# Loading the patches of tile 1 with the embedding weights, and summing a tile's experts in two accumulators

### What does this kernel compute?

```python
x = einsum('bnf,df->bnd', patches, W_lin) + b_lin            # F = 768, D = 256
h = concat([cls_tok, class_token, x]) + positions            # 38 tokens per image
a = layernorm(h)
Q, K, V = a @ Wq.T + bq, a @ Wk.T + bk, a @ Wv.T + bv        # one head of 128
h = h + softmax(causal(Q @ K.T) * 128**-0.5) @ V @ Wo.T + bo
b = layernorm(h)
g = softmax(b @ gate_w + gate_b)
w = g * (g >= 0.1);  w = w / w.sum()
h = h + sum(w[:, e:e+1] * (b @ expert_w[e] + expert_b[e]) for e in range(8))
```

### What does the change do?

The pieces of `wl` carry the patches of both raw tiles, a chunk row growing from 376 to 488 columns, and the transfer `load_x.1` is gone. TensorE takes each piece for tile 0 and then for tile 1 (`embed_raw0`, `embed_raw1`), and runs 16 warm-up matmuls instead of 13. Each tile has two accumulators: the even experts (and 7) start from `h2`, experts 1, 3 and 5 from the bias, which ScalarE copies from PSUM; one `merge` adds the two before expert 6. All the orders and the homes of the PSUM banks are laid anew. The matmuls, q and k among them, keep their number, shapes and types.

```diff
-WL_WIDE = D + 120
+WL_WIDE = D + RAW_TILES * OWN + 4
...
 ORDER = {
     "sync": (
-        "load_wl.0 load_wl.2 load_x.1 load_x.2 load_wqkv.0 load_x.3 load_late.0 load_x.4 load_onehot.0 "
-        "load_eb.0 load_ew.0 load_ew.1 load_ew.2 load_ew.3 load_ew.4"),
+        "load_wl.0 load_wl.2 load_x.2 load_wqkv.0 load_x.3 load_late.0 load_x.4 load_onehot.0 load_eb.0 "
+        "load_ew.0 load_ew.1 load_ew.2 load_ew.3 load_ew.4"),
     "tensor": (
...
-        "warm_up.10 warm_up.11 warm_up.12 embed_raw.0 embed_raw.1 embed_raw.2 embed_raw.3 embed_add.0 "
-        "embed_raw.4 embed_hi.0 embed_add.1 embed_hi.1 embed_lo.0 turn1.0 embed_lo.1 "
...
+        "warm_up.10 warm_up.11 warm_up.12 warm_up.13 warm_up.14 warm_up.15 embed_raw0.0 embed_raw1.0 "
+        "embed_raw0.1 embed_raw1.1 embed_raw0.2 embed_raw1.2 embed_raw0.3 embed_hi.0 embed_add.0 embed_hi.1 "
+        "embed_raw1.3 embed_add.1 bvo.0 embed_hi.2 embed_lo.0 embed_lo.1 turn1.0 embed_add.2 embed_lo.2 qk.0 "
...
     "vector": (
...
-        "logits.3 add_y.7 pick.3 add_y.8 start_acc.2 add_y.9 logits.4 add_y.10 add_y.11 pick.4 add_y.12 "
-        "start_acc.3 add_y.13 add_y.14 add_y.15 add_y.16 add_y.17 add_y.18 start_acc.4 add_y.19 add_y.20 "
-        "add_y.21 add_y.22 add_y.23 add_y.24 add_y.25"),
...
+        "add_y.25 add_y.26 add_y.27 add_y.28 add_y.29 merge.3 add_y.30 add_y.31 add_y.32 add_y.33 add_y.34 "
+        "add_y.35 add_y.36 add_y.37 merge.4 add_y.38 add_y.39"),
...
-        acc = sb("acc", [P, TILES, D])
+        acc = sb("acc", [P, 2, TILES, D])
...
+                elif stage == "start_acc":
+                    n = SLOTS_OF[i]
+                    act.wait_ge(biased, i + 1)
+                    nc.scalar.copy(acc[0:n, 1, i, :], bank_of("bias", i)[0:n, 0:D]).then_inc(acc_ready, 1)
...
-                elif stage == "start_acc":
-                    n = SLOTS_OF[i]
-                    dve.wait_ge(biased, i + 1)
-                    nc.vector.tensor_tensor(acc[0:n, i, :], bank_of("bias", i)[0:n, 0:D], h2[0:n, i, :],
-                                            ALU.add).then_inc(acc_ready, 1)
+                elif stage == "merge":
+
+                    n = SLOTS_OF[i]
+                    dve.wait_ge(y_added, EXPERTS * i + 6)
+                    nc.vector.tensor_tensor(acc[0:n, 0, i, :], acc[0:n, 0, i, :], acc[0:n, 1, i, :],
+                                            ALU.add).then_inc(merged, 1)
                 elif stage == "add_y":
...
+                    chain = e % 2 if e < 6 else 0
+                    before = acc[0:n, chain, t, :]
+                    if e == 0:
                         dve.wait_ge(gated_done, t + 1)
                         dve.wait_ge(weights_ready, t + 1)
-                        dve.wait_ge(acc_ready, t + 1)
+                        dve.wait_ge(h2_ready, t + 1)
+                        before = h2[0:n, t, :]
                     else:
...
+                        dve.wait_ge(y_done, y - t)
+                        if e == 1:
+                            dve.wait_ge(acc_ready, t + 1)
+                        elif e == 6:
+                            dve.wait_ge(merged, t + 1)
+                        else:
+                            dve.wait_ge(y_added, i if e == 7 else i - 1)
+                    nc.vector.scalar_tensor_tensor(
+                        out=acc[0:n, chain, t, :], in0=bank_of("y", y)[0:n, at:at + D], scalar=weights[0:n, t, e:e + 1],
+                        in1=before, op0=ALU.mult, op1=ALU.add).then_inc(y_added, 1)
...
-                elif stage == "embed_raw":
-
-                    t, cut = divmod(i, len(WL_CUTS))
-                    b = take_bank("embed", t) if cut == 0 else bank_of("embed", t)
-                    pe.wait_ge(x_in[1] if t else wl_in[cut], 16)
-                    c0, chunks = (0, FC) if t else WL_CUTS[cut]
-                    xs = x_tile(x_raw, 1) if t else wl_raw[:, :, D:D + OWN]
+                elif stage in ("embed_raw0", "embed_raw1"):
+
+                    t = int(stage[-1])
+                    b = take_bank("embed", t) if i == 0 else bank_of("embed", t)
+                    pe.wait_ge(wl_in[i], 16)
+                    c0, chunks = WL_CUTS[i]
                     for c in range(c0, c0 + chunks):
-                        nc.tensor.matmul(b[0:OWN, 0:D], xs[:, c, :], wl_raw[:, c, 0:D], start=c == 0, stop=False)
+                        nc.tensor.matmul(b[0:OWN, 0:D], wl_raw[:, c, D + t * OWN:D + (t + 1) * OWN],
+                                         wl_raw[:, c, 0:D], start=c == 0, stop=False)
```

More of the change, by code:

```diff
@@ L76 @@
     "sync": (
-        "load_wl.0 load_wl.2 load_x.1 load_x.2 load_wqkv.0 load_x.3 load_late.0 load_x.4 load_onehot.0 "
-        "load_eb.0 load_ew.0 load_ew.1 load_ew.2 load_ew.3 load_ew.4"),
+        "load_wl.0 load_wl.2 load_x.2 load_wqkv.0 load_x.3 load_late.0 load_x.4 load_onehot.0 load_eb.0 "
+        "load_ew.0 load_ew.1 load_ew.2 load_ew.3 load_ew.4"),
     "tensor": (
         "warm_up.0 warm_up.1 warm_up.2 warm_up.3 warm_up.4 warm_up.5 warm_up.6 warm_up.7 warm_up.8 warm_up.9 "
[13 rows of a table removed]
-    "scalar": (
[8 rows of a table removed]
-    "vector": (
[10 rows of a table removed]
[13 rows of a table added]
+    "scalar": (
[8 rows of a table added]
+    "vector": (
[11 rows of a table added]
     "gpsimd": (
-        "wl_lo.0 rstd1.0 x_lo.1 rstd1.1 rstd1.2 ew_lo.5 rstd1.3 ew_lo.10 ew_lo.7 rstd1.4 rstd2.0 ew_lo.1 "
-        "ew_lo.8 ew_lo.14 rstd2.1 ew_lo.6 weights.0 rstd2.2 rstd2.3 weights.1 rstd2.4 weights.2 weights.3 "
-        "weights.4"),
+        "wl_lo.1 rstd1.0 rstd1.1 ew_lo.0 rstd1.2 rstd1.3 ew_lo.12 ew_lo.4 rstd1.4 rstd2.0 ew_lo.11 ew_lo.10 "
+        "rstd2.1 weights.0 weights.1 rstd2.2 rstd2.3 rstd2.4 weights.2 weights.3 weights.4"),
 }
 BANK_USE = (
[9 rows of a table removed]
[8 rows of a table added]
 )
@@ L168, in build @@
         wl_lo = sb("wl_lo", [P, FC, D], F32R)
-        x_raw = sb("x_raw", [P, FC * (SLOTS - OWN)])
+        x_raw = sb("x_raw", [P, FC * (SLOTS - START[RAW_TILES])])
         x_hi = sb("x_hi", [P, FC * (SLOTS - START[RAW_TILES])], F32R)
@@ L234, in x_tile @@
         def x_tile(buf, t):
-            at = FC * (START[t] - START[1 if buf is x_raw else RAW_TILES])
+            at = FC * (START[t] - START[RAW_TILES])
             return buf[:, at:at + FC * SLOTS_OF[t]].rearrange("p (c n) -> p c n", c=FC)
@@ L289, in build @@
         biased, acc_ready, y_done, y_added = sem("biased"), sem("acc_ready"), sem("y_done"), sem("y_added")
+        merged = sem("merged")
         split_of = {"wl_hi": (wl_part, wl_raw, wl_hi), "x_hi": (x_part, x_raw, x_hi),
@@ L318, in loads @@
             elif stage == "load_x":
-                at, n = FC * (START[i] - OWN), FC * SLOTS_OF[i]
+                at, n = FC * (START[i] - START[RAW_TILES]), FC * SLOTS_OF[i]
                 engine.dma_start(x_raw[:, at:at + n], x_t[:, at:at + n]).then_inc(x_in[i], 16)
@@ L343, in _ @@
                 n = SLOTS_OF[t]
-                sp.dma_start(out[START[t]:START[t] + n, :], acc[0:n, t, :]).then_inc(out_stored, 16)
+                sp.dma_start(out[START[t]:START[t] + n, :], acc[0:n, 0, t, :]).then_inc(out_stored, 16)
             sp.wait_ge(out_stored, 16 * TILES)
@@ L589, in _ @@
                 elif stage == "add_y":
-                    t, es = Y_OF[i]
+                    t, e = divmod(i, EXPERTS)
                     n = SLOTS_OF[t]
-                    first = EXPERTS if es[0] == 0 else 0
-                    if first:
+                    y, (_, es) = next((y, use) for y, use in enumerate(Y_OF) if use[0] == t and e in use[1])
+                    at = es.index(e) * D + (EXPERTS if es[0] == 0 else 0)
+                    chain = e % 2 if e < 6 else 0
+                    before = acc[0:n, chain, t, :]
@@ L594, in _ @@
+                    if e == 0:
                         dve.wait_ge(gated_done, t + 1)
                         dve.wait_ge(weights_ready, t + 1)
-                        dve.wait_ge(acc_ready, t + 1)
-                    else:
[L598 to L605, removed]
+                        dve.wait_ge(h2_ready, t + 1)
+                        before = h2[0:n, t, :]
+                    else:
+                        dve.wait_ge(y_done, y - t)
[5 more added lines that the diff above has]
+                            dve.wait_ge(y_added, i if e == 7 else i - 1)
@@ L800 @@
     cols = cols.reshape(FC, P, SLOTS).transpose(1, 0, 2)
-    x_t = np.concatenate([cols[:, :, START[t]:START[t] + SLOTS_OF[t]].reshape(P, -1) for t in range(1, TILES)], axis=1)
+    x_t = np.concatenate([cols[:, :, START[t]:START[t] + SLOTS_OF[t]].reshape(P, -1) for t in range(RAW_TILES, TILES)], axis=1)
     w_and_x = np.zeros((P, FC, WL_WIDE), f32)
     w_and_x[:, :, 0:D] = a["L0_tok_W_lin"].T.reshape(FC, P, D).transpose(1, 0, 2)
-    w_and_x[:, :, D:D + OWN] = cols[:, :, 0:OWN]
+    w_and_x[:, :, D:D + RAW_TILES * OWN] = cols[:, :, 0:RAW_TILES * OWN]
     gate_w = a["L0_ffn_gate_w"].reshape(DC, P, EXPERTS)
```

### What does the profiler show before the change?

How to read it: one execution, slowest core, us unless ns; L and a number is a source line. 1 busy time by engine, 2 the same in 40 slices (tenths; PEclk the granted TensorE clock), 3 DMA queues, 4 the chain that set the end, 5 groups by cost and what they waited for, 6 DMA issues and landing times.

```text
span 66.2 us, 1275 instructions
## 1 busy us (share of the span) xinstructions
PE 60.9 (92%) x388; PEld 52.3 (79%) x388; DVE 48.8 (74%) x150; ACT 28.5 (43%) x97; POOL 26.6 (40%) x67
## 2 busy tenths in 40 slices
PE   5995689999999999999999999999999999999930
PEld 4644368999999999998678888888888887887920
DVE  0019495659999696897926899869969988899860
ACT  0382273097786789999560283271413101000000
POOL 4022009436646469919081658704572360000000
PEclk9999999999999999999999999999999999999997
DMA  0999999999700000000000000002000200102002
GB/s 0 265 405 355 367 398 394 299 410 404 280 0 0 10 0 0 10 0 0 10 0 0 0 0 0 0 1 70 0 5 4 67 10 15 64 0 79 0 0 79
DMA packets 3300, 6.62 MB, mean 100 GB/s; under 512 B 354, under 2 KB 1630, under 8 KB 3294
## 3 DMA queue, kind: packets, MB, share of 16 engines
q1 hardware_dynamic: 2745, 5.74, 24.3%
q10 hardware_dynamic: 549, 0.80, 3.5%
HBM read 5.92 MB, written 0.63 MB: 99 GB/s over the span
## 4 chain that ended last, share of the span: by engine, by line
PE 80%; DMA 9%; DVE 5%; ACTq 1%; issue 1%; DVEq 0%
PE bank L621 14%; PE bank L623 13%; PE bank L622 13%; DMA rows<-rows_in 9%; PE bank L691 7%; PE bank L703 4%; PE bank L644 4%; DVE acc L602 4%; PE bank L732 3%; PE bank L657 3%; PE bank L655 3%; PE bank L658 3%; PE bank L727 2%; PE bank L713 2%; PE bank L680 2%; PE bank L739 2%
## 5 line engine op out<-in xcount | busy, mean ns | idle before, releaser
L602 DVE SCALAR_TENSOR_TENSOR acc<-bank,weights,acc 128x256 f32<-128x256 f32 (+1 forms) x40 | 19.1, 482 | 1.6
L621 PE MATMUL bank<-ew_hi,xn_hi 128*128 128x512 f32 (+5 forms) x52 | 18.9, 364 | 0.0
L623 PE MATMUL bank<-ew_hi,xn_lo 128*128 128x512 f32 (+5 forms) x52 | 17.8, 343 | 0.0
L622 PE MATMUL bank<-ew_lo,xn_hi 128*128 128x512 f32 (+5 forms) x52 | 17.8, 343 | 0.0
L621 PEld LDWEIGHTS bank<-ew_hi,xn_hi 128*128 128x128 f32 (+1 forms) x52 | 9.6, 184 | 1.5
L623 PEld LDWEIGHTS bank<-ew_hi,xn_lo 128*128 128x128 f32 (+1 forms) x52 | 9.6, 184 | 1.4
L622 PEld LDWEIGHTS bank<-ew_lo,xn_hi 128*128 128x128 f32 (+1 forms) x52 | 9.6, 184 | 1.0
L375 POOL TENSOR_SCALAR var_eps<-moments 128x1 f32<-128x1 f32 (+1 forms) x10 | 2.8, 276 | 12.3 <-DVE moments L495 12.1
L370 POOL TENSOR_TENSOR ew_lo<-ew_raw,ew_hi 128x256 fp32r<-128x256 f32 (+1 forms) x7 | 5.9, 862 | 1.1 <-ACT ew_hi L408 0.6
L377 POOL TENSOR_TENSOR rstd<-var_eps,minus_half 128x1 f32<-128x1 f32 (+1 forms) x10 | 5.8, 582 | 0.8
L489 DVE TENSOR_TENSOR wl_lo<-wl_raw,wl_hi 128x512 fp32r<-128x512 f32 (+1 forms) x3 | 2.2, 743 | 4.8 <-ACT wl_hi L408 4.7
(11 more groups left out here) (94 smaller groups left out, 123.2 us busy)
## 6 DMA issues: line engine op xcount, KB each, us to landing
ew_raw<-expert_w SPq DMA_DIRECT2D x3, 512.0 KB, 10.0
x_raw<-x_t SPq DMA_DIRECT2D x3, 384.0 KB, 7.5
wqkv_raw<-wqkv_in SPq DMA_DIRECT2D x1, 384.0 KB, 7.1
out<-acc SPq DMA_DIRECT2D x3, 128.0 KB
wl_raw<-w_and_x ACTq DMA_DIRECT2D x1, 376.0 KB, 5.0
wl_raw<-w_and_x SPq DMA_DIRECT2D x1, 376.0 KB, 4.5
x_raw<-x_t SPq DMA_DIRECT2D x1, 342.0 KB, 5.9
late<-late_in SPq DMA_DIRECT2D x1, 317.0 KB, 7.8
```

Of the source, the lines that this page charges most:

```text
L602: nc.vector.scalar_tensor_tensor(out=acc[0:n, t, :], in0=bank_of("y", i)[0:n, first + j * D:first + (j + 1) * D], scalar=weights[0:n, t, e ...
L621: nc.tensor.matmul(out_ap, stat_hi, mov_hi, start=start, stop=False)
L622: nc.tensor.matmul(out_ap, stat_hi, mov_lo, start=False, stop=False)
L623: return nc.tensor.matmul(out_ap, stat_lo, mov_hi, start=False, stop=stop)
```

### How long did it take before?

| what | value |
|---|---|
| time, median of 3 | 68.33 us (68.07 to 68.51) |
| the profiled execution: time, its span | 68.24 us, 66.2 us |
| PE busy | 60.9 us (92%) |
| DVE busy | 48.8 us (74%) |
| ACT, POOL busy | 28.5 us, 26.6 us |
| chain that ended last | PE 80%, DMA 9%, DVE 5% |
| costliest DVE group, L602 (`add_y`) | x40, 19.1 us, 482 ns each |
| `start_acc`, L587, one of them | 0.41 us |

### What was expected?

TensorE was taken to bound the kernel, so only its gaps could move the time: +0.65 - 0.86 - 0.92, about -1.1 us, with 0.1 us given back for small stalls. Predicted 67.3 us, range 66.6 to 68.3.

### Did it help?

Change in run time: +1.8%.

The changed kernel takes 69.47 us (median of 4, 69.44 to 69.55) against 68.27 us before: a ratio of 1.0178, 95% interval 1.0152 to 1.0205. It is slower by 1.2 us, where 1.0 us less was forecast. The profiled execution took 69.55 us, its span is 67.7 us.

A forecast was written before the change was run, and what follows sets the result against it.

The forecast's parts named there:

- the 0.92 us for the wait for the table: TensorE's start: its idle wait for the table of positions should vanish, since 1.7 us more of matmuls lie ahead.
- two idle times of 0.72 and 0.92 us: TensorE's start: idle for the third piece of the weights and for the table of positions, to be filled by tile 1.
- 0.65 us for larger pieces: Opening loads: pieces grown by 30% land later, the third at about 6.3 instead of 5.70 us, costing 0.65 us.
- 0.86 us with work of tile 1: TensorE's start: the first two pieces take two chunks more, which saves 0.86 us.
- -1.1 us: TensorE's start: the approximate sum of +0.65, -0.86 and -0.92 us.
- 0.1 us for small stalls: Behind the start: 0.1 us of the gain is given back.
- this way to the other side: TensorE waits for tile 0's norm, turn, q/k copies and later attention: 1.5 us of stalls, 68.8 us; no separate chance given.
- A small gain in the tail: Tail: the two accumulators ease VectorE, but TensorE never waited for its adds, so at most 0.1 us.
- The three extra warm-ups hid: TensorE's start: about 0.25 us each, they end near 4.5 us and hide in the wait for the third piece.

### Why was the forecast wrong?

**The main cause.** The change is slower by 1.2 us because ScalarE's new order puts the bias step of V (`bv.0`) in front of the one-hot copy and of the high parts of tile 2. That step waits for a transfer which lands at about 10.07 us. ScalarE stands idle for 2.13 us, with the rows of the table there since 8.87 us, and TensorE then stands idle for 1.57 us waiting for the high part of tile 2. With this one step moved behind the high parts the kernel takes 68.33 us instead of 69.47, 1.14 us less and equal to the kernel before (ratio 1.0007, 0.9993 to 1.0022). Hoisting the same step in the kernel before cost 1.05 us in the one execution (of four) with a mean granted clock of 1.0. The Trainium skill ("Trainium Architecture — The Big Picture", section "Inside one NeuronCore") says that the engines have instruction streams of their own and synchronize only through semaphores. By that, an engine that waits at one step holds all that stand behind it, and the trace agrees: the high-part cast starts at 10.59 us behind the wait and at 9.07 us without it.

**The step that failed: the 0.92 us for the wait for the table.** The prediction took TensorE's two idle times of 0.72 and 0.92 us, charged 0.65 us for larger pieces, filled 0.86 us with work of tile 1, and let the wait for the table vanish because 1.7 us more of matmuls lie ahead of it; that made -1.1 us. It followed TensorE and the loads. It did not read the new order of ScalarE, which makes the one-hot block that the table add needs and the high parts that now come before that add. In place of the 0.92 us that were to go, a wait of 1.57 us for the high part stands there. Take as a milestone the moment when both raw tiles, their table adds and the high parts of tile 2 have been issued: the changed kernel reaches it 0.85 us late, and with the bias step moved back 0.52 us early. So the order of ScalarE is worth 1.37 us of the head.

Without that fault the lead is 0.52 us, half of the 1.1 us, though single traces leave this milestone open by some 0.3 us. Part of the rest is the term of 0.65 us for the larger pieces: VectorE takes the third piece at 6.67 us where it took it at 5.68, so the delay was 1.0 us.

**The second step that failed: that a lead at the head lasts.** The prediction gave back 0.1 us for small stalls behind the head. With the larger pieces alone (the old order kept) the lead at the milestone was 0.69 us, and 0.74 us was lost within the next 2.3 us, around one wait of 0.36 us for the norm of tile 0. The table's rows come 1.0 to 1.1 us later behind the larger pieces, so tile 0 is embedded at 9.62 instead of 8.60 us, and its chain (statistics, rstd on GpSimd, norm) runs beside TensorE and not on it. The prediction named this way to the other side, at a price of 1.5 us and with a small chance.

In the changed order the norm is not the place. There the stretch from the milestone to the last matmul is 0.49 us longer than before, and 0.63 us with the bias step moved back, with no wait shown for the norm. The same 343 matmuls stand further apart: the high-part matmuls of the experts take 11.00 us from start to start where they took 10.49, those of the embedding 1.77 instead of 1.57, the output projections 1.61 to 1.63 instead of 1.97. So the 0.1 us was 0.5 to 0.6 us. Whether the new order of neighbours or the new homes of the PSUM banks cost it stays open.

**What held.** The two accumulators change nothing in the time: alone they give 68.34 us, ratio 1.0000 (0.9981 to 1.0019). A small gain in the tail was allowed for; in fact the merge stands before the last two adds, and the last add ends 1.15 us after the start of the last matmul instead of 0.96, a loss of 0.19 us in the trace. The three extra warm-ups hid, though in the wait for the first piece and not for the third: they end at 4.33 us, and TensorE starts on that piece at 4.51 us instead of 3.79. The clock did not make the loss: from 5.53 us on its record is full, the gap of 1.57 us included, and the lower level before that costs at most 0.15 us.

**The sum as it turned out**, by the last add of the profiled runs: 0.85 us at the head, 0.49 us in the middle, 0.19 us in the tail, 1.53 us together. The medians of the times differ by 1.20 us; the 0.3 us between the two lie outside the span of the trace, where the kernels with two accumulators have 1.8 us and the others 2.0 to 2.1 us, for a reason that no run shows.

### What carries over to other kernels?

When an order is laid anew, read it for every engine, and look at each step that waits for a late transfer for what stands behind it; a side step with nothing urgent to feed belongs behind the work that feeds the busiest engine. A gap filled on the busiest engine can be lost again where it next needs a chain beside it (here the norm of the first tile, in the old order); find the first step that needs it and compare its time before counting the gain. A new order of the same matmuls has a price of its own, here 0.5 to 0.6 us, so test it without the rest of the change. Larger first pieces push back everything that lies behind them in the same queues, so price the small transfer behind them too.

### What was not expected of the hardware?

- In the kernel before with the bias step hoisted, TensorE's granted clock fell after idle times of 0.89 and 2.10 us: a mean of 0.59 from 10.30 to 14.50 us in the one traced. Three of four executions had mean clocks of 0.973 to 0.975 and took 1.5 to 2.1 us more than the fourth. A gap of 1.57 us in the changed kernel, behind an unbroken stretch of raw matmuls, did not do this in the profiled run. The Trainium skill ("TensorE: Matmul & The Clock Gate", section "What's actually happening") gives 1.2 GHz as the level of an idle TensorE, and of the start. Here the trace agrees in that the fall stands right behind an idle stretch.
- Putting a transfer of 156 KB in front of a piece of 488 KB in the same queue made the piece land at about 9.5 instead of 7.5 us. Its own issue came 0.65 us later, at 1.85 us. All loads together move 0.32 to 0.41 MB per us in this stretch, so the bytes of the small transfer alone would be 0.4 us by estimate. About 1 us of the delay is left unexplained.
- With the new pieces and 13 warm-ups three of four executions took 1.3 to 1.5 us more than the fourth; with 16 warm-ups none of ten did. No trace of a long one was taken.
- A mean granted clock of 1.0 does not say that TensorE ran at full level from the start. The clock record begins between 3.6 and 6.7 us in seven of the eight traces and is missing in one. With 16 warm-ups ahead of the pieces in the old order, the first five raw matmuls stand 0.42 to 0.56 us apart and the later ones 0.22 us, under a column that reads 1.00.
